# Two bank pairs and two evacuating engines in the prologue, and slot one-hots made by four narrow operations

## The diff under test

In the prologue, cells alternate between two pairs of banks, (G, ZY) and (F0, F1). ScalarE copies the first half of a cell, VectorE the second; VectorE does so for the cell before, after the `pick` of the present one, and ScalarE issues the store of the cell before after its copy of the present one. In the main stage cells keep banks G and ZY and ScalarE as before. There `TB` is made by four operations, one for each slot, that compare a 16-bit line in SBUF (`line_h`) with one value per partition (`slot_key`, fp32), in place of one operation that compares a fp32 line in PSUM, broadcast over the slots, with the slot keys, broadcast over the columns. Both new tables are made once.

```diff
@@ -117,6 +117,8 @@
         spill_raw = sb("spill_raw", [P, ROUTED, 3 * SPILL], FP16)
         slot_keys = slots_raw[:, :, :].rearrange("p g (s f) -> p g s f", f=2)[:, :, :, 0]
         spill_keys = spill_raw[:, :, :].rearrange("p g (u f) -> p g u f", f=3)[:, :, :, 1]
+        slot_key = sb("slot_key", [P, ROUTED, SLOTS])
+        line_h = sb("line_h", [P, REL_W], FP16)
         locals_ = sb("locals", [BLOCKS, SLOTS, ROUTED], FP16)
         spill = sb("spill", [P, ROUTED, SPILL], INT32)
 
@@ -210,7 +212,7 @@
         spill_of = G[:, 2 * SLOTS:2 * SLOTS + 3 * SPILL]
         count_at = C[:, 0:1]
         line = C[:, 0:REL_W]
-        Y = [G, ZY]
+        Y = [[G, ZY], [F[0], F[1]]]
 
         s_x = [sem(f"s_xin{i}") for i in range(NP)]
         s_src = sem("s_src")
@@ -574,7 +576,7 @@
                                           spill_of, ACT.Copy)
                 last.then_inc(s_kept, 1)
 
-            def evacuate_Y(l, cell, p, half):
+            def evacuate_Y(l, cell, p, half, banks=0):
                 at = cell + (l - 2) * CELLS
                 if half:
                     eng.wait_ge(s_Y[1], at + (YRING + 1))
@@ -582,11 +584,12 @@
                     eng.wait_ge(s_Y[0], at + 1)
                     eng.wait_ge(s_y_dram[p], cell * (16 // YRING) + ((l - 2) * CELLS + YRING - p) * (16 // YRING))
                 eng.activation(y_sb[0:SPAN, p, half * 2 * PARTSW:(half + 1) * 2 * PARTSW],
-                               Y[half][0:SPAN, 0:2 * PARTSW], ACT.Copy).then_inc(s_Y_sb[half], 1)
+                               Y[banks][half][0:SPAN, 0:2 * PARTSW], ACT.Copy).then_inc(s_Y_sb[half], 1)
 
             def store_Y(l, cell, p):
                 r = l - 2
-                eng.wait_ge(s_Y_sb[1], cell + (r * CELLS + 2))
+                eng.wait_ge(s_Y_sb[0], cell + (r * CELLS + 3))
+                eng.wait_ge(s_Y_sb[1], cell + (r * CELLS + 3))
                 eng.dma_start(y_dram[r].rearrange("(e j) n -> e j n", j=SPAN)[bass.ds(cell, 1), :, :]
                               .rearrange("a j n -> (a j) n"), y_sb[0:SPAN, p, :]).then_inc(s_y_dram[p], 16)
 
@@ -594,8 +597,8 @@
             eng.activation(rel[:, :], dst_sb, ACT.Copy).then_inc(s_target, 1)
             eng.sem_inc(s_R, 1)
             eng.sem_inc(s_A_sb, LEAD)
-            eng.sem_inc(s_Y_sb[0], 1)
-            eng.sem_inc(s_Y_sb[1], 1)
+            eng.sem_inc(s_Y_sb[0], 2)
+            eng.sem_inc(s_Y_sb[1], 2)
             for p in range(YRING):
                 eng.sem_inc(s_y_dram[p], 16)
             eng.wait_ge(s_srcs, 2)
@@ -623,12 +626,16 @@
                 if l >= 2:
                     for place in range(UNROLL):
                         eng.activation(index_p[:, place, :], spill[:, place, :], ACT.Copy).then_inc(s_index_p, 1)
-                    with eng.Fori(0, EARLY // UNROLL) as trip:
-                        e0 = eng.snap(trip * UNROLL, min_val=0, max_val=CELLS)
+                    def early_trip(e0, first):
                         for place in range(UNROLL):
-                            evacuate_Y(l, e0 + place, place % YRING, 0)
-                            evacuate_Y(l, e0 + place, place % YRING, 1)
-                            store_Y(l, e0 + place, place % YRING)
+                            evacuate_Y(l, e0 + place, place % YRING, 0, place % 2)
+                            if not (first and place == 0):
+                                store_Y(l, e0 + (place - 1), (place - 1) % YRING)
+
+                    early_trip(0, True)
+                    with eng.Fori(0, EARLY // UNROLL - 1) as trip:
+                        early_trip(eng.snap(trip * UNROLL + UNROLL, min_val=0, max_val=CELLS), False)
+                    store_Y(l, EARLY - 1, (EARLY - 1) % YRING)
 
                 def advance(places):
                     eng.reg_add(groups, groups, places)
@@ -804,7 +811,7 @@
             def project(l, n, cell=None):
                 eng.wait_ge(s_A_sb, n + (LEAD + 2))
                 if cell is not None:
-                    eng.wait_ge(s_Y_sb[1], cell + ((l - 2) * CELLS + 1))
+                    eng.wait_ge(s_Y_sb[1], cell + ((l - 2) * CELLS + 2))
                 for k in range(LAYER_K[l]):
                     for par in range(2):
                         last = eng.matmul(Z[par * D:par * D + WINDOW, :], A_sb[:, k, par * D:par * D + WINDOW],
@@ -858,14 +865,14 @@
                                           start=(t % 3 == 0), stop=(t >= 2))
                 last.then_inc(s_fill, 1)
 
-            def feed(l, cell, b, p, half):
+            def feed(l, cell, b, p, half, banks=0, behind=1):
                 at = cell + (l - 2) * CELLS
                 if not half:
                     eng.wait_ge(s_pick, at + 5)
-                eng.wait_ge(s_Y_sb[half], at + 1)
+                eng.wait_ge(s_Y_sb[half], at + (3 - behind))
                 for i in range(2):
                     slot = 2 * half + i
-                    last = eng.matmul(Y[half][0:SPAN, i * PARTSW:(i + 1) * PARTSW],
+                    last = eng.matmul(Y[banks][half][0:SPAN, i * PARTSW:(i + 1) * PARTSW],
                                       pick[:, p, slot * SPAN:(slot + 1) * SPAN],
                                       parts[:, bass.ds(b, 1), :].rearrange("p a n -> p (a n)"),
                                       start=True, stop=True)
@@ -902,9 +909,10 @@
                         e0 = eng.snap(trip * UNROLL, min_val=0, max_val=CELLS)
                         for place in range(UNROLL):
                             b = eng.snap((e0 + place) % BLOCKS, min_val=0, max_val=BLOCKS - 1)
-                            feed(l, e0 + place, b, place % YRING, 0)
-                            feed(l, e0 + place, b, place % YRING, 1)
-                    eng.wait_ge(s_Y_sb[1], (l - 2) * CELLS + EARLY + 1)
+                            feed(l, e0 + place, b, place % YRING, 0, place % 2, 2)
+                            feed(l, e0 + place, b, place % YRING, 1, place % 2, 2)
+                    eng.wait_ge(s_Y_sb[0], (l - 2) * CELLS + EARLY + 2)
+                    eng.wait_ge(s_Y_sb[1], (l - 2) * CELLS + EARLY + 2)
 
                 def head(i, n, h):
                     eng.wait_ge(s_A_sb, n + (LEAD - 1))
@@ -1318,7 +1326,8 @@
                 settled()
                 step(eng.tensor_copy(routed_i[:, :], routed[0:1, 0:1]))
                 step(eng.tensor_scalar(trips_i[:, :], routed[0:1, 0:1], -float(TRIPS - 1), float(TRIPS), MUL, ADD))
-                step(eng.tensor_scalar(slots_raw[:, :, :], slots_raw[:, :, :], routed[:, 0:1], None, MUL))
+                step(eng.tensor_scalar(slot_key[:, :, :], slot_keys, routed[:, 0:1], None, MUL))
+                step(eng.tensor_scalar(line_h[:, :], line_c[:, :], 1.0, None, ADD))
                 eng.tensor_scalar(spill_raw[:, :, :], spill_raw[:, :, :], routed[:, 0:1], None, MUL).then_inc(s_flags, 1)
 
             def pick_nodes(l, cell, p):
@@ -1326,6 +1335,13 @@
                 eng.wait_ge(s_loc[p], cell * (16 // YRING) + (r * CELLS + YRING - p) * (16 // YRING))
                 eng.wait_ge(s_Y[1], cell + (r * CELLS + 1))
                 eng.tensor_scalar(pick[:, p, :], locs[:, p, :], nth[:, 0:1], None, ALU.is_equal).then_inc(s_pick, 1)
+
+            def evacuate_Y(l, cell, p, banks):
+                r = l - 2
+                eng.wait_ge(s_Y[1], cell + (r * CELLS + YRING + 1))
+                eng.wait_ge(s_y_dram[p], cell * (16 // YRING) + (r * CELLS + YRING - p) * (16 // YRING))
+                eng.tensor_copy(y_sb[0:SPAN, p, 2 * PARTSW:4 * PARTSW], Y[banks][1][0:SPAN, 0:2 * PARTSW])\
+                   .then_inc(s_Y_sb[1], 1)
 
             groups = counter(eng, "vector_groups")
             sweeps = counter(eng, "vector_sweeps")
@@ -1366,10 +1382,16 @@
                 for b in range(BATCHES):
                     init(l, b)
                 if l >= 2:
-                    with eng.Fori(0, EARLY // UNROLL) as trip:
-                        e0 = eng.snap(trip * UNROLL, min_val=0, max_val=CELLS)
+                    def early_trip(e0, first):
                         for place in range(UNROLL):
                             pick_nodes(l, e0 + place, place % YRING)
+                            if not (first and place == 0):
+                                evacuate_Y(l, e0 + (place - 1), (place - 1) % YRING, 1 - place % 2)
+
+                    early_trip(0, True)
+                    with eng.Fori(0, EARLY // UNROLL - 1) as trip:
+                        early_trip(eng.snap(trip * UNROLL + UNROLL, min_val=0, max_val=CELLS), False)
+                    evacuate_Y(l, EARLY - 1, (EARLY - 1) % YRING, 1)
 
                 def trip_of(n, g0, tile0, route, first, m):
                     for place in range(RING):
@@ -1450,10 +1472,10 @@
                             par = place % 2
                             at = g0 + place
                             eng.wait_ge(s_A, n + (place + LEAD - 1))
-                            eng.tensor_tensor(TB[0:BLOCKS, par, :, :],
```

(7 more changed lines are left out.)

## The program it belongs to

```python
h = jnp.einsum('nd,rdf->rnf', x, W)          # 8 relations
msg = h[edge_type, src]
agg = jax.ops.segment_sum(msg, dst, num_segments=x.shape[0])
return agg + x @ root + bias
...
h = jnp.maximum(_layernorm(x, axis=-1), 0.0)
x = x + _L0_gnn_ref(h, ...)                  # two spline layers
h = jnp.maximum(_layernorm(x, axis=-1), 0.0)
x = x + _L1_gnn_ref(edge_index, h, edge_type_8, ...)   # two relation layers
```

## The kernel as it stood

| what | before |
|---|---|
| median time of 3 runs | 6724.72 us (6723.64 to 6729.82) |
| profiled execution, time / span | 6725.59 us / 6723.9 us |
| busy share PE, PEld, DVE, ACT, POOL | 80%, 47%, 69%, 49%, 67% |
| PE busy 4600 to 5000 us (fed part) | 400.00 of 400 us, granted clock 1.00 |
| PE busy 4110 to 4200 us (prologue) | 52.09 of 90 us, granted clock 0.50 |
| DMA over the span | 75 GB/s |

### One profiled run, no edit

How to read it: one execution, slowest core, us unless ns; L and a number is a source line. 1 busy time by engine, 2 the same in 40 slices (tenths; PEclk the granted TensorE clock), 3 DMA queues, 4 the chain that set the end, 5 groups by cost and what they waited for, 6 DMA issues and landing times.

```text
span 6723.9 us, 192278 instructions
## 1 busy us (share of the span) xinstructions
PE 5360.0 (80%) x58014; PEld 3170.6 (47%) x58014; DVE 4667.0 (69%) x8821; ACT 3278.4 (49%) x9852; POOL 4483.9 (67%) x4738
## 2 busy tenths in 40 slices
PE   5777878787776766667666664899999958999998
PEld 3444444444444333333333333455555534555555
DVE  7777777777775444444444453698889936889898
ACT  5666666666662222222222225566665455666653
POOL 5777777777776777777777762366667623666676
PEclk9888888878887677777777765799999958999999
DMA  3111111111112111111111115566664354666643
GB/s 110 26 26 26 26 26 26 26 26 26 26 26 63 26 26 26 26 26 26 26 26 26 26 37 163 136 155 156 156 156 115 79 152 133 156 156 155 157 110 93
DMA packets 451065, 502.58 MB, mean 75 GB/s; under 512 B 119417, under 2 KB 370297, under 8 KB 450489
## 3 DMA queue, kind: packets, MB, share of 16 engines
q0 software_dynamic: 150912, 154.84, 13.9%
q1 hardware_dynamic: 212280, 231.30, 12.3%
q10 hardware_dynamic: 87808, 115.66, 5.3%
HBM read 366.17 MB, written 139.11 MB: 75 GB/s over the span
## 4 chain that ended last, share of the span: by engine, by line
POOL 40%; PE 28%; issue 20%; DVE 5%; DVEq 2%; ACT 2%; ACTq 1%; POOLq 1%; DMA 0%; PEldq 0%; SPq 0%
POOL rows L450 40%; PE A L1023 6%; PE A L1004 5%; PE ZY L810 4%; PE A L1008 3%; PE G L868 3%; PE F L820 3%; PE ZY L868 3%; DVEq L1263 2%; ACT wide L584 2%; DVE T L1457 1%; ACTq L590 1%; PE A L801 1%; DVE H L1267 1%; PE F L781 1%
## 5 line engine op out<-in xcount | busy, mean ns | idle before, releaser
L450 POOL DMA_INDIRECT rows<-table,index x3168 | 2992.0, 944 | 972.9 <-issue 961.4
L801 PE MATMUL A<-T,rows 128*64 128x360 f32 (+1 forms) x6336 | 1690.5, 620 | 830.8 <-DMA rows<-table,index 802.8
L461 POOL DMA_INDIRECT rows_p<-table,index_p x1536 | 1448.9, 943 | 1095.4 <-ACT index_p L735 774.2
L539 ACT ACTIVATE A_sb<-A 128x360 f32<-128x360 f32 (+1 forms) x1568 | 706.0, 450 | 1381.5 <-PE A L801 1177.1
L1253 DVE TENSOR_TENSOR T<-N,coef 128x1440 f32<-128x1440 f32 (+1 forms) x784 | 1295.9, 1653 | 81.9
L1453 DVE TENSOR_TENSOR T<-C,slots_raw 98x1280 bf16<-98x1280 f32 x768 | 1145.6, 1492 | 110.0 <-PE A L1023 108.1
L1242 DVE TENSOR_TENSOR N<-N,rel 128x160 f32<-128x160 f32 (+1 forms) x784 | 260.1, 332 | 1229.9 <-PE A L801 1216.0
L801 PEld LDWEIGHTS A<-T,rows 128*64 128x64 f32 x6336 | 410.1, 167 | 1319.0 <-DMA rows<-table,index 849.4
L810 PEld LDWEIGHTS ZY<-wide,A_sb 128*40 128x40 f32 x14112 | 730.9, 169 | 241.5 <-issue 228.1
L545 ACT ACTIVATE Z_sb<-ZY 104x64 f32<-104x64 f32 x784 | 173.4, 221 | 1164.8 <-PE ZY L810 1141.1
L810 PE MATMUL ZY<-wide,A_sb 128*40 128x64 f32 x14112 | 733.7, 286 | 0.6 <-ACT A_sb L539 0.6
(11 more groups left out here) (167 smaller groups left out, 6323.1 us busy)
## 6 DMA issues: line engine op xcount, KB each, us to landing
y<-wide ACTq DMA_DIRECT2D x784, 144.0 KB
wide<-y SPq DMA_DIRECT2D x768, 147.0 KB
wide<-loc SPq DMA_DIRECT2D x784, 96.0 KB
rows<-table,index POOLq DMA_INDIRECT x3168
rows_p<-table,index_p POOLq DMA_INDIRECT x1536
table<-H SPq DMA_DIRECT2D x16, 640.0 KB, 4.0
H<-x SPq DMA_DIRECT2D x2, 3136.0 KB, 10.8
table<-x SPq DMA_DIRECT2D x4, 960.0 KB, 11.0
```

What stands on the lines that cost most here:

```text
L450: eng.indirect_dma_start(rows[:, place, t, :], None, table[l], bass.IndirectOffsetOnAxis(ap=index[:, place, t:t + 1], axis=0),).then_inc(s ...
L461: eng.indirect_dma_start(rows_p[:, place, t, :], None, table[l], bass.IndirectOffsetOnAxis(ap=index_p[:, place, t:t + 1], axis=0),).then_i ...
L539: eng.activation(at[0:height, :, :], A[par][0:height, 0:ks * WINDOW].rearrange("p (k n) -> p k n", n=WINDOW), ACT.Copy)\
L801: return eng.matmul(A[par][half * D:(half + 1) * D, 0:LAYER_K[l] * WINDOW], rows_t, T[:, par, t, 0:LAYER_K[l] * WINDOW], start=(t < 2), st ...
```

## A guess before measuring

ScalarE's copies and issue were taken to bound the prologue, TensorE the fed part and, after the change, the tail. 6725 us less 83 (prologue) and 29 (tail) gave 6613 us, range 6583 to 6660.

## Measured

The kernel now needs 0.98% less time.

The kernel after takes 6661.8 us (6660.96 to 6662.35, 3 runs) where the kernel before took 6724.72 us. The ratio is 0.9902, with a 95% interval of 0.9888 to 0.9915: about 63 us, or 1%, faster, where 112 us had been forecast. The time lies 1.8 us above the stated range.

The account below looks back on a forecast made before the run.

Parts of the forecast that it names:

- Prologue, who sets the pace: Prologue: no engine full; VectorE and TensorE wait for each other through ScalarE's two copies and store issue, 1.48 us a cell.
- Prologue, the size: Prologue: a cell falls to 1.1 us, rings of four and DMA share included; 0.37 us off 224 cells, 83 us.
- After the prologue: Stages after the prologue: all 83 us saved in the prologue were taken as on the path; no loss was named.
- Fed part: Fed part: TensorE busy 400 of 400 us, so a shorter one-hot on VectorE, busy 360 us, buys nothing.
- Tail: Tail, 104 groups a layer: TensorE's 2.36 us sets the pace, GpSimd some seven groups ahead; 0.14 us times 208, some 29 us.
- The way to end slower: Over 768 groups: fast compares hold up GpSimd's gathers, 3.1 us a group instead of 2.5, near 6770 us; slower given 0.04.

## Review

### Why the prediction fell short

**Main cause.** The change makes the kernel 63 us faster (6724.72 to 6661.8 us) chiefly because the prologue's cell is no longer bound by ScalarE, which made both copies of a cell and issued its store. The cell falls from 1.50 and 1.53 us in the two layers to 1.25 us, 58.0 us for 224 cells. The tails, the last 104 groups of each layer, give another 24.2 of their 525.7 us, since the four short compares take VectorE off the path there. Some 16 us are lost again in between. With the old compare put back, so with the change of the prologue alone, the kernel took 6679.92 us; with the four compares alone, on the kernel before, 6703.46 us. Where it falls short of the 112 us that were forecast, the largest part is the prologue, 58 us for 83: the new limit there is the landing of the cells' stores.

**Prologue, who sets the pace: right.** The prediction held that no engine was full and that ScalarE's two copies and one issue made the loop. The chain of waits of the kernel before, 4110 to 4250 us, is nearly all ScalarE and its queue (ACTq):

```profile
by line: ACT wide L584 33.5%; issue 32.7%; ACTq L590 22.8%; PE G L868 4.4%; ACTq L583 2.3%; PE ZY L868 1.4%; DVE wide L1328 1.4%; ACTq L626 1.1%; ACTq L589 0.9%
```

With two bank pairs and ScalarE still copying everything, the two prologues together took 348.1 us against 339.1 us before: nothing gained. With both engines copying and one bank pair they took 314.2 us; with both parts of the change 281.1 us. The split of the copies is the condition, and the second pair pays only with it.

**Prologue, the size: wrong, and this is the step that failed.** The prediction took 1.1 us a cell, "Rings of four places and a DMA share near 0.75 add something", and from that 83 us. Measured are 1.25 us and 58.0 us. The ring of stores was priced as a small addition when it became the limit: a place is free for the next copy only when its store has landed, and 86.6% of the chain from 4110 to 4225 us are stores in flight, 3.0 to 4.3 us each from issue to landing, 3.6 us on average. With a ring of eight places the kernel took 6623.25 us, the two prologues 251.4 us, the cells 1.14 and 1.11 us, and the waits for stores went off the chain. So 1.1 us was about right for the engines and the line loads, and wrong for the stores.

With four places, 3.6 us of flight and the 1.0 us that lies between a landing and the next store from the same place (4140.84 to 4141.86 us), a cell would take an estimated 1.15 us. The chain shows what makes it longer (start, us, what):

```profile
4146.66 3.62 DMA y<-wide
4150.30 0.04 ACT wide L586
4150.35 0.04 issue
4150.40 0.04 issue
4150.44 0.05 ACTq L593
4150.55 0.03 issue
4150.58 3.52 DMA y<-wide
```

The landing at 4150.3 us lets ScalarE start the copy of the cell four further on. Behind that copy, in ScalarE's order, stands the store of the cell before it, which goes out at 4150.58 us: the third store after the one that landed. In 24 of 27 such steps between 4110 and 4225 us the chain goes on by three cells, not four, and three cells in 3.6 + 0.3 us are 1.3 us each. The change itself put each store behind the next cell's copy, so the ring of four mostly works as one of three. The ring of eight takes both limits away; four places with the store issued ahead of that copy were not tried.

**After the prologue: not in the prediction.** It took every microsecond saved in the prologue as saved at the end. But the gap, the stretch of the plain groups between the last cell of the prologue and the first spill matmul, grew by 9.3 us over the two layers. Before, VectorE had only picks to make in the prologue, and its preparations for the next stage ran beside the last cells. Now it makes the last copy and waits 1.6 us for a store (in flight 4.33 us) ahead of it, and from the start of that copy to the first one-hot of the plain groups 3.6 us pass. With the last two copies moved to ScalarE, the gaps fell from 67.2 to 61.5 us and the kernel to 6647.87 us. In the first layer the late start of VectorE makes 3.5 of the 4.7 us. The other part goes with TensorE's clock: it was granted 0.50 in the prologue of both kernels, and in the gap it was back at 1.00 some 12 us after the last cell matmul before (the window 4268 to 4272 us), and some 20 us after it in the kernel after (4250 to 4254 us), with the same matmuls done meanwhile at half speed.

**Fed part: right in what it said, with a small loss it didn't see.** The prediction gave the shorter compare no gain here, since TensorE is full. TensorE is busy 400 of 400 us before and after, and VectorE's relief from 360 to 300 us bought nothing; with the four compares alone the fed parts, the 280 groups of each layer with a cell beside them, took 1656.1 us against 1655.7 us. The whole change adds 6.7 us. Part of it is the clock. In the first layer the fed part begins at a granted clock of 0.50 for about 8 us (4263.6 to some 4272 us), where before it did so for about 2 us (4285.7 to 4288 us), which explains some 3 of its 5.3 us by half speed; in the second it does so for 5 us where before it was 8. What is left, some 2.5 us a layer, is spread evenly. From the 20th to the 279th group TensorE's spill matmuls took 767.0 us before and 767.1 us with the four compares alone, but 769.4 us after and 769.3 us with the old compare put back: 9 ns a group, which go with the change of the prologue. What that change adds in the main stage is a second wait of ScalarE ahead of each store; it wasn't tried by itself, so the cause stays open.

**Tail: mechanism right, size 5 us off.** The prediction had TensorE set the pace, at 2.36 us a group in place of 2.5, for all 104 groups, on a lead of seven groups that GpSimd's gathers have at the start. Forecast were 29 us, measured 24.2. The four compares took 1.26 us a group (four of 315 ns), not 1.1 to 1.2, which did no harm. What cost was the end of the tail: TensorE set the pace only while GpSimd's lead could be used. Windows of the tail of after, first for VectorE's spill one-hot, one a group, then for the gathers, two a group (length, busy and number, clock, DMA share, GB/s):

```profile
5100.00:5150.00 50.00, 17.03 (x21) 1.00 0.36 89
5150.00:5200.00 50.00, 17.63 (x22) 1.00 0.38 91
5200.00:5250.00 50.00, 17.19 (x22) 1.00 0.37 89
5250.00:5300.00 50.00, 16.84 (x22) 1.00 0.36 89
5300.00:5340.00 40.00, 12.39 (x16) 1.00 0.36 83
...
5100.00:5150.00 50.00, 37.80 (x41) 1.00 0.36 89
5150.00:5200.00 50.00, 38.11 (x40) 1.00 0.38 91
5200.00:5250.00 50.00, 37.81 (x41) 1.00 0.37 89
5250.00:5300.00 50.00, 37.80 (x41) 1.00 0.36 89
5300.00:5340.00 40.00, 30.43 (x32) 1.00 0.36 83
```

An instruction that crosses the edge of two windows counts in both. From 5100 to 5300 us VectorE and TensorE went through 85 groups and GpSimd gathered for 80. By the starts of gathers and spill matmuls in the trace, GpSimd was seven groups ahead when the tail began, as forecast, and from about the 70th group on two groups ahead: a gather lands some 3 us after its issue (on the chain 2.92 us at 5282.01, 3.20 us at 5289.60), so the last two groups of the lead can't be spent. Up to there a group took 2.36 us, after it 2.5 us, GpSimd's pace; the last 16 groups took 40 us. The lead that could be spent was five groups and not seven; the tail came to 2.41 us a group instead of 2.36. The miss stayed small since the gain of a group was taken too low as well: before, a group took 2.53 us (262.8 us for 104), so that 2.36 us throughout would have given 35 us and not 29.

**The way to end slower: it exists, but is small.** The prediction's strongest rival was that the short compares hold up GpSimd's gathers. They do touch them. Over the whole program a gather takes 961 ns on average with them and 943 without, by the profile's page of after and that of the kernel with the old compare put back:

```profile
L463 POOL DMA_INDIRECT rows_p<-table,index_p x1536 | 1475.4, 961 | 1029.3 <-ACT index_p L742 693.2
```

```profile
L461 POOL DMA_INDIRECT rows_p<-table,index_p x1536 | 1449.1, 943 | 1049.7 <-ACT index_p L740 707.7
```

The price is 18 ns on 943, where the rival supposed 0.3 us a gather (3.1 us a group instead of 2.5). Its end near 6770 us doesn't come out of its own terms either: 768 groups of 3.1 us are 2381 us, the fed parts and tails took 2181 us before, and 6725 - 83 + 199 is 6841 us. The Trainium skill, page "SBUF — State Buffer", section "SBUF: two separate sides", says that a VectorE operation in a two-port mode locks GpSimd out of the ports that the two share, so that GpSimd cannot write the descriptors of its DMAs meanwhile. The direction of these rows agrees with it, if the compares run in such a mode, which no row shows; a compare here is only some 0.3 us long, and each gather is delayed by little.

### What to carry to other kernels

When a loop of copy and store gets shorter, ask how long one store is in flight, and how many stores can be in flight at once: the time divided by that number is the shortest turn. A ring that was invisible at 1.5 us a turn can bind at 1.25 us. Count the stores and not the places: where an engine issues a store behind a copy that waits for a free place, a place is lost. Splitting a copy over two engines and doubling the banks are worth something together and may be worth nothing apart, so each should be priced by the loop that it shortens. And an engine that takes over work at the end of one stage is late for its own work in the next; let it leave the last pieces to the other engine. A lead over the next engine can be spent only down to what one piece of work needs to arrive.

### What the runs showed of the hardware

On the chain of waits a store of 144 KB (96 partitions) took 3.0 to 4.3 us from issue to landing in the prologue of the kernel after, where the DMA engines moved 196 GB/s at a share of 0.64. With the ring of eight, at 221 GB/s and a share of 0.70, the 96 KB line loads on the chain took 3.5 to 5.2 us. The DMA engines were not full in either, and the stores' time acted as latency: doubling the places in their ring raised the throughput by 25 GB/s.

A compare of 320 columns from 16-bit data in SBUF took 282 ns at best and 298 ns in the median, while a pick with 384 columns, a fifth more, took 308 to 320 ns on average. By these two widths, and on different numbers of partitions (98 and 128), most of such a short operation doesn't grow with its columns. The Trainium skill, page "VectorE: DVE Perf Modes", section "The TRN2 errata — SBUF-src ops pay a fixed extra latency per instruction", says that operations reading SBUF pay a fixed time each, so that many small tiles pay it many times. These two widths agree in kind. So the four compares, which write the same 1280 columns as the one from fp32 data in PSUM did, took 1.26 us against its 1.49 us, a small gain.

From 4110 to 4200 us, in the first prologue, TensorE's clock was granted 0.50 (1.2 GHz) before, after and with the ring of eight, though TensorE was busy 52, 60 and 66 of the 90 us; so none of the prologue's gain came from the clock.
